# Quad loads in four parts, a routing of three rounds, and its first chunks loaded during the last quad

**Profiler page.** The page is one execution under the profiler, slowest core; times in us unless marked ns, Lnnn a source line. Parts: engine busy times, 40 slices in busy tenths (PEclk is TensorE's granted clock), DMA queues, the critical chain, the costliest instruction groups (busy, mean ns, idle before and its releaser), DMA issues.

```text
span 1987.5 us, 28332 instructions
## 1 busy us (share of the span) xinstructions
PE 1732.0 (87%) x9130; PEld 915.7 (46%) x9131; DVE 1280.3 (64%) x3072; ACT 865.5 (44%) x1003; POOL 363.2 (18%) x478
## 2 busy tenths in 40 slices
PE   6999248999999999999999999975729999999965
PEld 3444124444444444444444444424625666666644
DVE  3588277777777777777777776605845555555536
ACT  2766332455555555555555564551311222221235
POOL 0111111102111121111211111100673111111111
PEclk9999657899999999999999998997759999999988
DMA  3455436002011020020210203017631111111144
GB/s 100 146 193 190 158 136 223 7 2 92 18 38 65 8 83 27 25 79 7 71 38 17 86 7 118 7 29 208 205 118 30 48 43 47 47 43 48 43 130 148
DMA packets 99498, 155.31 MB, mean 78 GB/s; under 512 B 10752, under 2 KB 60736, under 8 KB 99008
## 3 DMA queue, kind: packets, MB, share of 16 engines
q1 hardware_dynamic: 84928, 122.53, 18.8%
q0 software_dynamic: 14464, 31.40, 4.5%
HBM read 87.90 MB, written 65.35 MB: 77 GB/s over the span
## 4 chain that ended last, share of the span: by engine, by line
PE 70%; DVE 8%; issue 6%; ACT 6%; DMA 5%; SPq 3%; POOL 2%; DVEq 0%; ACTq 0%; POOLq 0%
PE att_ps_s L882 22%; PE exp_ps_h L1524 12%; PE att_ps_o L901 12%; PE att_ps_m L860 10%; PE exp_ps_y L1542 6%; ACT att_probs L929 3%; DMA route_a_inv<-inv_rows 2%; PE pre_ps_q L312 2%; SPq L764 2%; PE exp_ps_t L1532 2%; POOL sorted_rows L1410 2%; PE pre_ps_h L312 1%; DMA out_parts<-att_out_t 1%; DVE att_maxima L943 1%; PE exp_ps_x L1513 1%
## 5 line engine op out<-in xcount | busy, mean ns | idle before, releaser
L929 ACT ACTIVATE att_probs<-att_ps_s 128x1024 f32<-128x1024 f32 (+3 forms) x640 | 563.7, 895 | 484.6 <-PE att_ps_s L882 476.6
L882 PE MATMUL att_ps_s<-att_queries,att_keys 49*128 49x512 f32 (+3 forms) x2560 | 631.5, 560 | 20.9 <-ACT att_probs L929 11.5
L943 DVE TENSOR_REDUCE att_maxima<-att_ps_m 128x1 f32<-128x512 f32 x768 | 487.2, 684 | 152.5 <-PE att_ps_m L860 148.0
L860 PE MATMUL att_ps_m<-att_keys,att_queries 48*128 48x512 f32 (+3 forms) x1280 | 503.8, 603 | 55.6 <-DVE att_maxima L946 48.6
L860 PEld LDWEIGHTS att_ps_m<-att_keys,att_queries 48*128 48x128 f32 x1280 | 196.7, 192 | 346.8 <-DVE att_maxima L943 138.3
L882 PEld LDWEIGHTS att_ps_s<-att_queries,att_keys 49*128 49x128 f32 x2560 | 242.0, 191 | 128.0 <-ACT att_probs L929 85.3
L946 DVE CUSTOM_DVE_ANT_0 att_ps_m<-att_ps_m,att_future 128x128 f32<-128x128 f32 (+3 forms) x512 | 240.4, 514 | 73.1 <-PE att_ps_m L860 71.8
L901 PE MATMUL att_ps_o<-att_probs,att_values 128*32 128x512 f32 (+3 forms) x2560 | 269.6, 536 | 14.1 <-POOL att_probs L1023 14.1
L1524 PE MATMUL exp_ps_h<-keep_w,exp_rows_t 128*128 x568 | 257.6, 596 | 5.4 <-DVE exp_rows_t L1557 5.4
L1599 ACT ACTIVATE exp_hidden<-exp_product 128x512 f32<-128x512 f32 x71 | 44.9, 632 | 350.0 <-DVE exp_product L1582 350.0
L1023 POOL TENSOR_SCALAR_AFFINE_SELECT att_probs<-att_probs 128x512 f32<-128x512 f32 x128 | 81.1, 634 | 490.8 <-ACT att_probs L929 490.8
(11 more groups left out here) (180 smaller groups left out, 1483.3 us busy)
## 6 DMA issues: line engine op xcount, KB each, us to landing
att_queries<-q_parts SPq DMA_DIRECT2D x64, 192.0 KB
att_keys<-k_parts SPq DMA_DIRECT2D x64, 192.0 KB
exp_rows<-sorted_rows SPq DMA_DIRECT2D x71, 129.0 KB, 2.3
v_rows<-pre_v_sb SPq DMA_DIRECT2D x8, 1024.0 KB, 4.4
q_parts<-pre_waves SPq DMA_DIRECT2D x16, 512.0 KB, 3.1
k_parts<-pre_waves SPq DMA_DIRECT2D x16, 512.0 KB, 4.5
att_values<-v_rows SPq DMA_DIRECT2D x32, 256.0 KB
out_parts<-att_out_t POOLq DMA_DIRECT2D x32, 256.0 KB, 5.9
```

Source lines behind the costliest of these rows:

```text
L860: pe.matmul(take()[:, 0:width], queries[g % 2][half, c, r, P * q:P * q + P], keys[g % 2][half, k, r, 0:width], start=True, stop=True).then ...
L882: mm = pe.matmul(score_tile(unit, first, last)[:, e], keys[g % 2][half, k // TPC, r, P * (k % TPC):P * (k % TPC) + P].bitcast(F32), querie ...
L929: act.activation(probs[:, step % PROBS, DUO * r:DUO * r + DUO, first:last], score_tile(unit, first, last), ACT.Exp, scale=SCALE).then_inc( ...
L943: dve.tensor_reduce(to, buf[:, 0:width], AX.X, ALU.max).then_inc(s_mr, 1)
```

**Timings so far.**

| what | value |
|---|---|
| time, median of 3 runs | 2007.47 us (2002.73 to 2011.36) |
| the profiled execution's own time | 1989.1 us |
| its span | 1987.5 us |
| busy: PE, DVE, ACT, POOL | 87%, 64%, 44%, 18% of the span |
| last value sum of the attention ends, on the chain | 1334.4 us |
| first expert's matmul on the chain (a transpose) | 1486.4 us |
| PE busy from 220 to 240 us, and its granted clock | 0.00 us, 0.54 |

**Computes.**

```python
def _layernorm(x, axis=-1, eps=1e-05):
    m = jnp.mean(x, axis=axis, keepdims=True)
    v = jnp.var(x, axis=axis, keepdims=True)
    return (x - m) / jnp.sqrt(v + eps)
...
# attention: B, S, D, H = 2, 2048, 256, 16; HD = 16
q, k, v = split(x @ Wq), split(x @ Wk), split(x @ Wv)
scores_dot = jnp.einsum('bihd,bjhd->bhij', q, k) * scale
q_amp, k_amp = _amp_norm(q), _amp_norm(k)      # softplus over its root mean square per head
q_phi, k_phi = math.pi * jnp.tanh(split(x @ Wqp)), math.pi * jnp.tanh(split(x @ Wkp))
scores_phase = (jnp.einsum('bihd,bjhd->bhij', q_amp * jnp.cos(q_phi), k_amp * jnp.cos(k_phi))
                + jnp.einsum('bihd,bjhd->bhij', q_amp * jnp.sin(q_phi), k_amp * jnp.sin(k_phi))) * scale
scores = jnp.where(causal, scores_dot + lam * scores_phase, -jnp.inf)
attn = jax.nn.softmax(scores, axis=-1)
att = jnp.einsum('bhij,bjhd->bihd', attn, v).reshape(b, s, d) @ Wo
x = _layernorm(x + att)
...
# experts: NE, HID, TOPK = 8, 512, 2
gating = jax.nn.softmax(x @ Wg + bg, axis=-1)
top_k_indices = jnp.argsort(gating, axis=-1)[..., -TOPK:]
h1 = jnp.einsum('bsd,edh->bseh', x, W1) + b1
h3 = jnp.einsum('bsd,edh->bseh', x, W3) + b3
expert_outputs = jnp.einsum('bseh,eho->bseo', jax.nn.silu(h1 * h3), W2) + b2
mixed = sum over the two chosen experts of their gate * their output
x = _layernorm(x + mixed @ Wf + bf)
```

**Modification.**

1. The first quad's loads come chunk by chunk in iterations 4 to 7 of the preparation, each waiting for its own chunk's stores, instead of all in iteration 7.
2. The first two chunks of the routing (attention output and inverse sums) are loaded during the last quad, into the upper 16 KB of the even quad buffer. The bias of the first expert matrix, which was loaded there, is loaded after the attention, as the last of five `later` loads.
3. The routing's places come in three rounds (lags up to 3) instead of four. ScalarE scales and shifts the rows of the layer norm; VectorE makes the shift. The variance takes fewer steps on VectorE, in the last stage too, and two copies per chunk are left out.
4. The inverses of the attention's last outputs are made and stored in the routing's code, and GpSimd makes the routing's constants at the attention's start.

```diff
                 sp.dma_start(at(rows_v, i), v_sb[:, :].rearrange("p t h w -> p t (h w)")).then_inc(s_vout, 16)
 
             def load_first_quad(i, p):
-                if i == NCH - 1:
-                    sp.wait_ge(s_vout, 16 * QC)
+                if i < QC:
+                    sp.wait_ge(s_vout, 16 * (i + 1))
                     for kind in range(KINDS):
-                        for side in range(2):
-                            sp.wait_ge(s_out[kind][side], STORED * QC // 2)
-                    first_quad(sp)
+                        sp.wait_ge(s_out[kind][p], STORED * (i // 2 + 1))
+                    first_quad(sp, i)
 
             def store(i, kind, p):
                 if kind == 0:
@@ -281,11 +280,11 @@
 
             pipelined(sp, NCH, [
                 (load, 0),
+                (load_first_quad, 4),
                 (lambda i, p: store(i, 0, p), 1),
                 (store_v, 1),
                 (lambda i, p: store(i, 1, p), 3),
-                (lambda i, p: store(i, 2, p), 3),
-                (load_first_quad, 0)])
+                (lambda i, p: store(i, 2, p), 3)])
             sp.wait_ge(s_vout, 16 * NCH)
             for kind in range(KINDS):
...
         self.rows_k = k_parts.rearrange("n f x d r t -> n x f d (r t)")
         self.rows_v = v_rows.rearrange("(n k p) w -> n p k w", k=TPC, p=P)
 
-    def load(self, sp, g):
-
-        for c in range(QC):
-            row, arrived = g // NQ * QC + c, self.loaded[g % 2][c]
-            for tile, rows in ((self.queries, self.rows_q), (self.keys, self.rows_k)):
-                for e in range(DUO):
-                    sp.dma_start(tile[g % 2][HALF * e:HALF * e + FEAT, c].rearrange("f r t -> f (r t)").bitcast(F32),
-                                 rows[row, DUO * (g % NQ) + e]).then_inc(arrived, 16)
-            sp.dma_start(self.values[g % 2][:, TPC * c:TPC * c + TPC],
-                         self.rows_v[row, :, :, g % NQ * QUAD * VW:(g % NQ + 1) * QUAD * VW]).then_inc(arrived, 16)
-
-
-def attend(nc, block, features, quads, out_parts, inv_rows, first_weights, biases):
+    def load(self, sp, g, c):
+
+        row, arrived = g // NQ * QC + c, self.loaded[g % 2][c]
+        for tile, rows in ((self.queries, self.rows_q), (self.keys, self.rows_k)):
+            for e in range(DUO):
+                sp.dma_start(tile[g % 2][HALF * e:HALF * e + FEAT, c].rearrange("f r t -> f (r t)").bitcast(F32),
+                             rows[row, DUO * (g % NQ) + e]).then_inc(arrived, 16)
+        sp.dma_start(self.values[g % 2][:, TPC * c:TPC * c + TPC],
...
+def attend(nc, block, features, quads, made, out_parts, inv_rows, first_weights, biases):
 
     plan = Plan().made()
+    last_event = max(i for i, event in enumerate(plan) if event[0] == "values")
+    late = [event[1] for event in plan[last_event:] if event[0] == "invert"]
+    plan = [event for i, event in enumerate(plan) if i <= last_event or event[0] != "invert"]
     with ExitStack() as stack:
         n_ = Names(nc, stack, "att")
...
                     sp.wait_ge(s_scores, (g - 1) * len(UNITS))
                     sp.wait_ge(s_pv, (g - 1) * STEPS)
                 if g < QUADS:
-                    quads.load(sp, g)
+                    for c in range(QC):
+                        quads.load(sp, g, c)
                 if g == 1:
                     for to, rows in first_weights:
                         sp.dma_start(to, rows).then_inc(s_expert, 16)
...
                 for e in range(DUO):
                     row = HALF * e + FEAT
                     pool.dma_start(keys[i][row:row + 1].rearrange("p c r t -> p (c r t)").bitcast(F32), ones[0:QC * DUO * CH // (P // 2)]).then_inc(s_one, 16)
+                if i == 0:
+                    made.make(pool)
 
             def place_max(n):
 
...
                 elif event == "invert":
                     invert(*what)
 
+        def last_inverses(dve):
+            for n in late:
+                dve.wait_ge(s_store[n % 2], 32 * (n // 2 + 1))
+                if n >= 2:
+                    dve.wait_ge(s_kept[n % 2], 16 * (n // 2))
+                dve.reciprocal(inverse[:, n % 2], sums[:, n % 2]).then_inc(s_inv, 1)
+
...
                     store(*what)
                 elif event == "invert":
                     store_inverse(*what)
+
+        def store_last_inverses(pool):
+            for n in late:
+                g, c = divmod(n, QC)
+                pool.wait_ge(s_inv, n + 1)
...
         self.s_rstd = n.sem("rstd_ready")
         self.s_done = n.sem("rows_normed")
 
-    def statistics(self, dve, i, rows, in_order=False):
-
-        if since(i, 1) and not in_order:
-            dve.wait_ge(self.s_done, i * TPC)
+    def statistics(self, dve, i, rows):
+
         for t in range(TPC):
             dve.bn_stats(self.stats[:, t], rows[:, t]).then_inc(self.s_stats, 1)
         even_mean, even_m2, odd_mean, odd_m2 = (self.stats[:, :, j] for j in (1, 2, 4, 5))
         dve.wait_ge(self.s_stats, i * TPC + TPC)
-        dve.tensor_tensor(self.mean, even_mean, odd_mean, ALU.add).then_inc(self.s_step, 1)
         dve.tensor_tensor(self.gap, even_mean, odd_mean, ALU.subtract).then_inc(self.s_step, 1)
         dve.tensor_tensor(self.m2, even_m2, odd_m2, ALU.add).then_inc(self.s_step, 1)
-        dve.wait_ge(self.s_step, i * 6 + 3)
-
-        dve.tensor_scalar(self.mean, self.mean, 0.5, None, ALU.mult).then_inc(self.s_step, 1)
+        dve.tensor_tensor(self.mean_twice, even_mean, odd_mean, ALU.add).then_inc(self.s_step, 1)
+        dve.wait_ge(self.s_step, i * 4 + 2)
+
         dve.scalar_tensor_tensor(self.gap, self.gap, 0.25, self.gap, ALU.mult, ALU.mult).then_inc(self.s_step, 1)
-        dve.tensor_scalar(self.m2, self.m2, 1.0 / D, None, ALU.mult).then_inc(self.s_step, 1)
-        dve.wait_ge(self.s_step, i * 6 + 6)
-        dve.tensor_tensor(self.var, self.m2, self.gap, ALU.add).then_inc(self.s_var, 1)
+        dve.wait_ge(self.s_step, i * 4 + 4)
+        dve.scalar_tensor_tensor(self.var, self.m2, 1.0 / D, self.gap, ALU.mult, ALU.add).then_inc(self.s_var, 1)
 
     def root(self, act, i, eps):
 
@@ -1097,14 +1111,14 @@
...
         act.activation(self.rstd[:, :], self.var, ACT.Sqrt, bias=eps).then_inc(self.s_std, 1)
 
-    def apply(self, dve, i, out, rows):
+    def scale_and_shift(self, dve, i, shift, ready):
 
         dve.wait_ge(self.s_std, i + 1)
         dve.reciprocal(self.rstd[:, :], self.rstd[:, :]).then_inc(self.s_rstd, 1)
         dve.wait_ge(self.s_rstd, i + 1)
-        for t in range(TPC):
-            dve.tensor_scalar(out(t), rows[:, t], self.mean[:, t:t + 1], self.rstd[:, t:t + 1],
-                              ALU.subtract, ALU.mult).then_inc(self.s_done, 1)
+        if since(i, 1):
+            dve.wait_ge(self.s_done, i * TPC)
+        dve.scalar_tensor_tensor(shift[:, :], self.mean_twice, -0.5, self.rstd[:, :], ALU.mult, ALU.mult).then_inc(ready, 1)
 
 
...
 
-def route(nc, block, small, features, attended, x, out_parts, inv_rows, W2, bf, keep, sorted_rows):
+class RouteConstants:
+
+
+    COUNT = 9
+
+    def __init__(self, nc, stack, small):
+        n = Names(nc, stack, "route")
+        self.before = n.sb(small, "before", [P, P], BF16)
+        self.ones = n.sb(small, "ones", [P, P], BF16)
+        self.eps = n.sb(small, "eps", [P, 1])
+        self.number = n.sb(small, "number", [P, NE])
+        self.starts = n.sb(small, "starts", [P, NE])
+        self.reached = n.sb(small, "reached", [P, NE])
+        self.token = n.sb(small, "token", [P, NT])
+        self.ones_f = n.sb(small, "ones_f", [P, NE])
+        self.tile_no = n.sb(small, "tile_no", [P, SLOT_TILES])
+        self.s_made = n.sem("constants_begun")
+        self.s_const = n.sem("constants")
...
         n = Names(nc, stack, "route")
         ident = features.ident
-        attention = Region(PROBS_AT + 32 * KB, 16 * KB)
+        attention = Region(EVEN + 24 * KB, 16 * KB)
...
-            sp.wait_ge(attended.s_pv, QUADS * STEPS)
-            later = weight_blocks(w2, W2)
-            loads = len(later)
-
             for i in range(NCH):
                 p = i % 2
                 if i >= 2:
...
+                if i == 1:
+                    sp.wait_ge(attended.s_pv, QUADS * STEPS)
+                    sp.dma_start(x_rows[:, 0], rows_in[0]).then_inc(s_xin[0], 16)
                 if i >= 2:
                     sp.wait_ge(norm.s_done, (i - 1) * TPC)
-                sp.dma_start(x_rows[:, p], rows_in[i]).then_inc(s_xin[p], 16)
+                if i >= 1:
+                    sp.dma_start(x_rows[:, p], rows_in[i]).then_inc(s_xin[p], 16)
                 while i >= 1 and len(later) > loads * (NCH - 1 - i) // (NCH - 1):
                     sp.dma_start(*later.pop(0)).then_inc(s_last, 16)
             sp.wait_ge(s_y, NCH)
...
                 mm.then_inc(s_count, 1)
-            pipelined(pe, NCH, [(project, 1), (project_gates, 3), (count_before, 4), (turn_x1, 2)])
```

(128 more changed lines are left out.)

**Effect.** Run time went down by 2.8%.

| what | before | after |
|---|---|---|
| time, median of 4 runs | 2009.41 us (2002.73 to 2015.18) | 1954.45 us (1948.98 to 1955.03) |
| ratio, with its 95% interval | 1 | 0.9721 (0.9685 to 0.9758) |
| span of the profiled execution | 1987.5 us | 1947.3 us |

The change makes the kernel 55 us faster by the medians and 40 us by the two profiles.

A forecast was written before the change was run, and what follows sets the result against it. SyncE's queue was taken to bound the preparation's end, TensorE the attention, and GpSimd's 64 scatters the routing's end. 2007.5 - 30 (preparation) - 18 (routing) - 2 (constants, variance) = 1957 us, between 1940 and 1975.

The forecast's parts named there:

- About 30 us from the preparation: End of preparation: spreading the first quad's loads shrinks VectorE's 34.8 us stall to 4 to 5 us, gaining about 30 us.
- About 18 us from the routing: Routing: first scatter some 17 us earlier, 83 us of scatters follow with a few us of gaps; about 18 us gained.
- About 9 us from the early first division: Routing start: first division finds its data at once, VectorE waits for the last output's landing anyway; about 9 us back.
- About 9 us from one round less: Routing: one round less on the way to the first places gives about as much as the early division, about 9 us.
- the rounds keep their pace: Routing: rounds with loads keep their pace, as the next chunk's load still takes 13.18 us to land.
- Scaling on ScalarE doesn't shorten the rounds: Routing: moving the normalisation to ScalarE does not shorten the next chunk's load, 13.18 us of landing.
- 2 us from constants and shorter steps: The constants and shorter variance steps give 2 us more.
- The other side, 2014 us: Preparation and routing: four SyncE iterations each overfull by 10 us, moved bias slows loads by 15 us; about 2014 us.

The follow-up runs named there:

- second profile: The kernel before, unchanged, run and profiled once more; measured 2015.39 us, span 2013.8 us.

**Why the time fell as it did, and which step was mis-sized.**

The main cause is the order of SyncE's queue at the end of the preparation. Before, all loads of the first quad were issued in one piece of 36 us, ahead of stores whose landing VectorE needed to reuse a buffer; VectorE stood still for 34.8 us, and the attention's first score matmul came at 281.3 us. With the loads issued chunk by chunk, alone, in the kernel before, that wait fell to 6.1 us and the time to 0.9866 of before, 28 us by the medians; taken out of the changed kernel, the wait was back at 35.0 us and the time at 0.9916. The Trainium skill's page "DMA: Bandwidth & Descriptors", section "Anatomy of one DMA — SWDGE (gpsimd) path", says that a wait for a semaphore is spent on the issuing sequencer, ahead of the dispatch. The trace agrees for the new order, where SyncE stood through a store's landing of 6.62 us before it issued the last batch of loads. The 36 us of the old order were another thing, the issuing of the loads itself: twenty in one piece, of which eight took 2.3 to 5.8 us each, while every load of that last batch took 0.5 to 0.8 us. Why the price rises in one piece is not shown. The longest of the twenty, on the chain of before (start us, us, what):

```profile
...
206.33 5.83 SPq L764
...
```

Step by step:

- *About 30 us from the preparation.* Right, though one term in it was not. The first score matmul came at 249.8 us instead of 281.3, 31.5 us earlier in the profiles. A batch of loads was taken to cost SyncE 9 us, a quarter of 36; each of the four took 3.6 us. Either fits into the iterations, which took 24.8 us there instead of 23.9, so the error did not reach the time. VectorE's short waits came to 9.3 us instead of the 4 to 5 us foreseen.
- *About 18 us from the routing, since the first scatter comes 17 us earlier and the 83 us of scatters follow it with a few us of gaps.* The first half held: counted from the last value sum, the first scatter came 21 us earlier. The second was the mis-sized term. The gaps were 19.8 us instead of the 5.8 us in the profile that the prediction was made from, because scatters at 83 us for eight chunks (10.3 us each) outrun places that come every 12.9 us. GpSimd waits for the places up to the seventh chunk's, and these set the end; in that old profile its last wait was for the fifth chunk's. The last scatter came 6 us earlier than in that profile, and 14.5 us earlier than in the second profile of the same kernel.
- *About 9 us from the early first division.* It came 11.6 us earlier, 2.3 us of them because it no longer waits for GpSimd's constants. VectorE's wait for the last output's landing (6.5 us) now stands behind it and took little of this: the second division still came 10 to 11 us earlier than in the three profiles of the old routing. The head start was lost later, so the step that failed is that the rounds keep their pace. From the first division to the last they took 89.0 us (86 to 91 in the other kernels with the change) instead of 80 to 83, and the last division came only 2 to 5 us earlier (table below).
- *About 9 us from one round less.* Right in size at the end, where it lies behind the last division: 50.5 us from there to the last scatter with three rounds, 59.6 with four put back into the changed kernel (53.5, 60.5 and 61.0 us in the old routing). With four rounds put back the kernel took 1964.53 us, 0.9785 of before against 0.9721.
- *Scaling on ScalarE doesn't shorten the rounds.* Right: with the scaling back on VectorE the routing took 144.8 us instead of 146.7, and the kernel 0.9761 of before, an interval (0.9733 to 0.9789) that overlaps that of the whole change (0.9685 to 0.9758).
- *2 us from constants and shorter steps.* The constants' 2.3 us are seen ahead of the first division, in VectorE's waits of before, as `DVE keep_x L1305 <- POOL route_reached L1407: 2.3, 1, 2.3`. The stages behind the routing took 2.9 us less in the profile of the changed kernel than in the first one of before; over all profiles they took 498.2 to 501.8 us with the change and 500.5 to 502.7 without, so a gain by the shorter steps is not settled.
- *The other side, 2014 us, by overfull iterations and the moved bias.* Neither came: the iterations with batches grew by 0.9 us and not by 10, and with that bias and the weights issued behind all chunk loads the kernel took the same time (0.9726 of before against 0.9721).

Starts of the divisions and of the last scatter in the routing, in us from the start of the attention's last value matmul:

| kernel | division 1 | 2 | 6 | 8 | last scatter |
|---|---|---|---|---|---|
| before | 12.6 | 22.8 | 67.3 | 92.9 | 146.4 |
| before, second profile | 12.0 | 23.3 | 67.0 | 94.5 | 155.0 |
| before with the loads spread, else unchanged | 12.0 | 22.1 | 64.8 | 91.8 | 152.8 |
| after | 1.0 | 12.1 | 57.3 | 90.0 | 140.5 |

So the sum of 50 us is made up otherwise than forecast: about 32 us from the preparation, some 12 us from the routing (159 us in the mean of three old ones, 147 in the new one and in the new one without spread loads), 2 us from the end. Against the profile that the prediction was made from, whose routing of 152 us was the shortest old one, the new routing gained only 5.6 us. The remaining 9 us of the 55 between the medians stay open; the attention alone varied from 1052 to 1063 us without change of code, with a granted clock of 0.97 in the shorter half of the profiles and 0.96 in the longer. A luckier clock does not make the 40 us between the profiles of the two kernels: its mean rose from 0.932 to 0.941, but in the attention (0.97) and the routing (0.69) it was the same in both, and it rose in the preparation, from 0.88 to 0.93, where TensorE no longer stands idle. That the forecast of 1957 us came within 3 us of the measured 1954.45 is in part luck: a routing term some 6 us too large and 9 us that no stage explains lie on opposite sides.

Also open is what sets the pace of the rounds, and why they are slower with the change. The loads of the last chunk stood behind SyncE's wait of 10.2 us for scaled rows and took 12.7 us to land, but with the weights and the bias out of their way the last division came only 2.6 us earlier, and the last scatter no earlier. Places came every 12.0 to 12.9 us in all profiles but the first (9.8), whether the weights were loaded between the chunks or behind them, with three or four rounds, with the scaling on either engine.

**What to carry to other kernels.**

A queue that both loads ahead and stores is one line: a block of early loads delays every store behind it, and the wait shows up on an engine that only wants its buffer back. Spread such a block over the iterations before, each part behind the stores that it needs.

When the last stage of a chain starts earlier, compare its own pace with that of what feeds it before adding up its work: if the feeder is slower, the end moves by what is gained at the last item that it has to wait for. Here a round less in the software pipeline was worth one drain step at the end, 8.9 us, while of a head start of 11.6 us at the beginning 2 to 5 us were left at the last division.

**What the hardware showed that was not expected.**

TensorE's small matmuls nearly doubled in time behind its waits. Start us, us, of after, TensorE's timeline (idle before it in brackets):

```profile
...
1335.07 1.95 PE L1136 MATMUL route_ps_g<-keep_wg,route_x_t 128*128 128x8 f32 x16 [0.77 <-ACT route_x_t L1331]
...
1414.78 1.97 PE L1128 MATMUL route_ps_n<-pre_ident,keep_x 128*128 128x128 f32 x8 [9.45 <-ACT keep_x L1340]
...
1417.84 3.58 PE L1136 MATMUL route_ps_g<-keep_wg,route_x_t 128*128 128x8 f32 x16 [0.75 <-ACT route_x_t L1331]
...
```

Sixteen matmuls of the same shape took 1.95 us at a granted clock of 1.00 (1335.0 to 1337.1 us) and, in the drain, after TensorE had stood idle for 9.45 us, 3.58 us at 0.50 (1417.8 to 1421.5 us). The ends of matmuls in a trace are modelled, but VectorE, which waited for them, took up the results 1.98 and 3.63 us after their starts. It is not the drain alone: the matmuls of two chunks in mid-routing took 3.58 us as well. Busy time by stretch of after (us; PE, PEld, DVE, ACT, POOL, then the granted clock, DMA share, GB/s):

```profile
...
1392.40:1405.00 12.60, 9.34 (x53) 7.74 (x53) 8.92 (x36) 5.35 (x10) 7.12 (x8) 0.74 0.28 96
1405.00:1428.00 23.00, 6.76 (x55) 6.34 (x55) 9.05 (x51) 6.05 (x9) 11.92 (x13) 0.52 0.20 72
...
```

The granted clock was 0.52 in the second stretch, nearly all of it at the lower level of 1.2 GHz. So a round with such a wait pays twice: for the wait, and for the lower clock behind it. The Trainium skill's page "TensorE: Matmul & The Clock Gate", section "Part 1: The HAM clock gate (the "warmup" mystery)", has the lower of two clocks as the state of an idle TensorE; these rows agree.

The granted clock also moved without any change to the code: over the runs of the kernel before that list it, it lay between 0.920 (2015.39 us) and 0.932 (1989.1 us), with the shorter times at the higher clocks in the main, so one profile can lie 18 us from the median.
